# State-space steps of a four-layer tower: GpSimd makes the input products, VectorE the output products in halves

## The diff under test

GpSimd now makes the input products of states 1 to 15, each for both halves in one operation, as soon as the scans of two states earlier have freed the buffer; VectorE makes that of state 0. VectorE makes the output products, one operation of 128x576 per half, both behind the two scans of their state. The semaphores keep their meaning: `dbx_done` counts input products, `hc_done` output products, `scan_half` scans.

```diff
@@ gpsimd
             pool.sem_inc(sem("hc_done"), 2)
-            with pool.Fori(0, NS // 4) as i:
+            def input_of(i, n):
+
+                pool.wait_ge(sem(f"B{n}"), 16 * i + 16)
+                pool.wait_ge(sem("scan_half"), 8 * i + 2 * n)
+                nc.gpsimd.tensor_tensor(dBx[:, n % 2, :, :], dx[:, :, :], bcB[:, n:n + 1, :].to_broadcast([128, KD, T]),
+                                        ALU.mult).then_inc(sem("dbx_done"), 1)
+
+            pool.wait_ge(sem("dbx_done"), 1)
+            for n in range(1, 4):
+                input_of(0, n)
+            with pool.Fori(1, NS // 4) as i:
                 for n in range(4):
-                    pool.wait_ge(sem("scan_half"), 8 * i + (2 * n + 4))
-                    pool.wait_ge(sem("hc_read"), 4 * i + (n + 1))
-                    pool.wait_ge(sem(f"C{n}"), 16 * i + 16)
-                    nc.gpsimd.tensor_tensor(hC[:, n % 2, :, :], hs_[:, n % 2, :, :],
-                                            bcC[:, n:n + 1, :].to_broadcast([128, KD, T]), ALU.mult)\
-                        .then_inc(sem("hc_done"), 1)
+                    input_of(i, n)
@@ vector
-            def input_of(i, n):
-
-                dve.wait_ge(sem(f"B{n}"), 16 * i + 16)
-                if not (isinstance(i, int) and 8 * i + 2 * n == 0):
-                    dve.wait_ge(sem("scan_half"), 8 * i + 2 * n)
-                v.tensor_tensor(dBx[:, n % 2, :, :], dx[:, :, :], bcB[:, n:n + 1, :].to_broadcast([128, KD, T]), ALU.mult)\
-                    .then_inc(sem("dbx_done"), 1)
-
             def scan(i, n):
...
+            def output_of(i, n):
+                dve.wait_ge(sem(f"C{n}"), 16 * i + 16)
+                dve.wait_ge(sem("hc_read"), 4 * i + (n + 1))
+                for d in range(KD):
+                    dve.wait_ge(sem("scan_half"), 8 * i + (2 * n + d + 3))
+                    ins = v.tensor_tensor(hC[:, n % 2, d, :], hs_[:, n % 2, d, :], bcC[:, n, :], ALU.mult)
+                ins.then_inc(sem("hc_done"), 1)
+
             dve.wait_ge(sem("dA_zero"), KD)
-            input_of(0, 0)
-            with dve.Fori(0, NS // 4 - 1) as i:
+            dve.wait_ge(sem("B0"), 16)
+            v.tensor_tensor(dBx[:, 0, :, :], dx[:, :, :], bcB[:, 0:1, :].to_broadcast([128, KD, T]), ALU.mult)\
+                .then_inc(sem("dbx_done"), 1)
+            with dve.Fori(0, NS // 4) as i:
                 for n in range(4):
-                    input_of(i + (n + 1) // 4, (n + 1) % 4)
                     scan(i, n)
-            for n in range(4):
-                if n < 3:
-                    input_of(NS // 4 - 1, n + 1)
-                scan(NS // 4 - 1, n)
+                    output_of(i, n)
```

## The program it belongs to

```python
def _L1_attn_ref(x_in, W_in, W_x, W_dt, b_dt, A_log, D_param, W_out, ln_g, ln_b):
    xz = x_in @ W_in
    x, z = (xz[..., :D], xz[..., D:])
    proj = x @ W_x
    delta_raw = proj[..., :D]
    B_ssm = proj[..., D:D + N]
    C_ssm = proj[..., D + N:]
    delta = jax.nn.softplus(delta_raw @ W_dt + b_dt)
    A = -jnp.exp(A_log)
    dA = jnp.exp(jnp.einsum('bld,dn->bldn', delta, A))
    dBx = jnp.einsum('bld,bln->bldn', delta * x, B_ssm)

    def step(h, inp):
        dA_t, dBx_t, C_t = inp
        h = dA_t * h + dBx_t
        y_t = jnp.einsum('bdn,bn->bd', h, C_t)
        return (h, y_t)
    ...
    y = jnp.moveaxis(ys, 0, 1) + x * D_param
    y = y * jax.nn.silu(z) @ W_out
    ...
```

## The kernel as it stood

| | |
|---|---|
| time, median of 3 | 964.85 us (964.4 to 967.9) |
| profiled execution | 965.48 us, span 963.6 us |
| VectorE input products, 128x1152 (L1492) | 16 of 1358 ns |
| VectorE scans, 128x576 (L1500) | 32 of 1340 ns |
| GpSimd output products, 128x1152 (L1117) | 16 of 3488 ns |
| ScalarE exponentials (L973) | 32 of 731 ns |
| the states, from the first input product to the end of TensorE's last sum | 293.97 to 361.95 us |

### Profiler output for the unedited kernel

How to read it: one execution, slowest core, us unless ns; L and a number is a source line. 1 busy time by engine, 2 the same in 40 slices (tenths; PEclk the granted TensorE clock), 3 DMA queues, 4 the chain that set the end, 5 groups by cost and what they waited for, 6 DMA issues and landing times.

```text
span 963.6 us, 13337 instructions
## 1 busy us (share of the span) xinstructions
PE 703.8 (73%) x4550; PEld 576.8 (60%) x4550; DVE 371.4 (39%) x1064; ACT 257.0 (27%) x585; POOL 144.1 (15%) x109
## 2 busy tenths in 40 slices
PE   7656248999373563997294459999991468999997
PEld 5455237889242332675162347989990356999995
DVE  1334750000419978466642952111114533111113
ACT  1223104344143330345146411212210011122211
POOL 1000020000205980013100404000004004000004
PEclk9655658999596997698698669999996678999999
DMA  9500055887132620000200006799974006599962
GB/s 314 191 0 0 0 198 166 293 299 243 31 101 72 152 71 0 1 1 1 98 1 0 0 1 245 243 306 323 323 260 147 0 1 242 175 319 323 314 224 80
DMA packets 40175, 138.68 MB, mean 144 GB/s; under 512 B 5920, under 2 KB 20560, under 8 KB 28528
## 3 DMA queue, kind: packets, MB, share of 16 engines
q1 hardware_dynamic: 37264, 132.39, 41.4%
q0 software_dynamic: 2880, 5.90, 1.9%
HBM read 126.92 MB, written 11.35 MB: 143 GB/s over the span
## 4 chain that ended last, share of the span: by engine, by line
PE 61%; DVE 17%; DMA 6%; issue 6%; ACT 6%; POOL 3%; DVEq 0%; SPq 0%; ACTq 0%; POOLq 0%
PE PS L400 58%; DVE arena L1500 4%; DMA arena<-x_slots 2%; PE PS L409 2%; DMA arena<-w_moe 2%; POOL arena L1104 2%; DVE stats L1185 2%; PE PS L439 1%; DMA arena<-w_down 1%; DMA x_slots<-XH,posu 1%; DVE arena L1607 1%; DVE arena L1610 1%; DMA arena<-y_slots,posu 1%; POOL arena L1117 1%; DVE H L1375 1%
## 5 line engine op out<-in xcount | busy, mean ns | idle before, releaser
L400 PE MATMUL PS<-arena 128*128 128x128 f32 (+4 forms) x3328 | 412.4, 278 | 60.2 <-POOL arena L1133 22.1
L400 PEld LDWEIGHTS PS<-arena 128*128 128x128 f32 (+2 forms) x3328 | 365.7, 172 | 96.0 <-issue 37.6
L1331 DVE TENSOR_TENSOR arena<-arena,PS 128x384 f32<-128x384 f32 (+1 forms) x62 | 30.2, 488 | 204.6 <-ACT arena L850 204.6
L409 PE MATMUL PS<-ident,XH 96*128 96x96 f32 x96 | 17.5, 372 | 96.2 <-DVE XH L1195 96.2
L1104 POOL DMA_INDIRECT arena<-y_slots,posu x30 | 27.9, 930 | 377.6 <-DMA y_slots<-arena 369.4
L850 ACT ACTIVATE arena<-PS 128x384 f32<-128x384 f32 x62 | 30.4, 490 | 165.9 <-PE PS L400 165.9
L409 PEld LDWEIGHTS PS<-ident,XH 96*128 96x128 f32 x96 | 14.1, 204 | 100.7 <-DVE XH L1195 93.8
L400 PE MATMUL PS<-arena,ident 128*128 128x512 f32 (+1 forms) x128 | 40.4, 462 | 37.3 <-POOL arena L1117 37.3
L1117 POOL TENSOR_TENSOR arena<-arena 128x1152 f32<-128x1152 f32 x16 | 55.8, 3488 | 52.2 <-DVE arena L1500 51.4
L1343 DVE SCALAR_TENSOR_TENSOR H<-arena,wgt,H 96x256 f32<-96x256 f32 x30 | 14.3, 477 | 114.6 <-DMA arena<-y_slots,posu 114.0
L1093 POOL DMA_INDIRECT x_slots<-XH,posu x30 | 27.8, 927 | 200.6 <-DVE posu L1293 192.3
(11 more groups left out here) (247 smaller groups left out, 806.5 us busy)
## 6 DMA issues: line engine op xcount, KB each, us to landing
arena<-w_moe SPq DMA_DIRECT2D x31, 1152.0 KB, 6.1
arena<-w_moe SPq DMA_DIRECT2D x31, 1024.0 KB, 5.3
arena<-w_moe SPq DMA_DIRECT2D x24, 1026.0 KB, 6.6
arena<-bc_scratch SPq DMA_DIRECT2D x32, 288.0 KB, 3.8
arena<-x_slots SPq DMA_DIRECT2D x43, 128.0 KB, 2.5
y_slots<-arena SPq DMA_DIRECT2D x43, 128.0 KB, 5.2
wsh<-w_sh SPq DMA_DIRECT2D x1, 2176.0 KB, 8.9
wl_s<-w_l SPq DMA_DIRECT2D x1, 2048.0 KB
```

What stands on the lines that cost most here:

```text
L400: return nc.tensor.matmul(out_, l, r, start=start, stop=stop, skip_group_check=True)
L409: last = nc.tensor.transpose(o_, XH[:, j, 128 * d:128 * (d + 1)], ident[0:TT, 0:TT])
L1331: ins = v.tensor_tensor(hid_b[x][:, 0:full], sg_s[x][:, 0:full], PS[:, 2 * x + 1, 0:full], ALU.mult)
```

## Expected

VectorE was taken to bound the states before, with a period of about 3.9 us. Durations alone made a tie within 1 us; 14 waits of 2.5 us added 35 us, giving 1000 us, range 991 to 1006.

## On the chip

The kernel now needs 3.6% more time.

The changed kernel takes 998.69 us (median of 10 runs, 994.2 to 1005.83) against 965.36 us (10 runs, 962.53 to 970.91): a ratio of 1.0358, 95% interval 1.0325 to 1.0391. The ratio is that of the means of the ten runs, not of the medians (1.0345). It is slower by about 33 us.

A forecast was written before the change was run, and what follows sets the result against it.

The forecast's parts named there:

- The cause: Between VectorE's two queued half products of a state, the released GpSimd product goes in first; second half and next scans wait.
- The size of one wait: GpSimd's product holds up VectorE's second half product for about 2.5 us at the boundary between the halves.
- The number of waits: The wait happens behind states 0 to 13, as GpSimd has no product left after that: 14 x 2.5 = 35 us.
- The period: One state's scans, first half product, GpSimd's operation and second half product: 2.6 + 0.7 + 2.5 + 0.7 = 6.5 us.
- The small terms: By durations alone, a tie within 1 us: 16 times 0.1 us more, against savings ahead of first and behind last scan.
- The way back that was named: Strongest other way: VectorE's queued second half keeps GpSimd out, GpSimd still fits into 4.0 us; 964 us, no separate chance given.

## Looking back

### Why the prediction was right

The prediction was 1000 us with a range of 991 to 1006 and a chance of 0.78 for slower; 998.69 us was measured. Point by point:

- **The cause.** The change cuts VectorE's product of a state into two operations of 128x576 queued behind each other, just when a GpSimd operation that the scans have released is waiting. At the boundary between the two, GpSimd goes in for its whole operation, and VectorE's second half and the next scans stand behind it. In the changed kernel the two halves take 3.81 us instead of 1.40 us behind the scans of 14 of the 16 states. With the output product made in one operation, and everything else of the change in place, the kernel took 965.88 us, 1.000 times the kernel before (0.9979 to 1.0022). With the two halves kept and only GpSimd's start moved behind the second, it took 965.7 us (1.0014, 0.9986 to 1.0042). And the kernel before, given nothing but the split of its own VectorE product, took 1002.35 us in its one run. So the boundary with a GpSimd operation waiting at it is the main cause of the loss, 14 x 2.41 = 33.7 us; the exchange of the two engines' work costs nothing that these runs can tell from zero.
- **That the wait takes place at a boundary of queued operations.** It was read from one place of the trace before, where a VectorE product took 1.75 us in place of 0.68 (the median of its line) with a GpSimd operation beside it. It came true at every one of the 14 states where GpSimd had an operation waiting, and at neither of the last two. One place is thin ground, but it was not a chance event: at another place of the same trace a VectorE product of 128x576, the size that matters here, took 1.83 to 1.84 us in place of 0.76, three times.
- **The size of one wait.** Predicted 2.5 us, from a GpSimd product's 2.47 us behind the end of VectorE's; measured 3.81 - 1.40 = 2.41 us. With GpSimd's product cut in halves the wait was 1.20 us (one run): it is about as long as the one GpSimd operation that goes in.
- **The number of waits.** 14, predicted and seen: GpSimd makes the products of states 1 to 15, that of state 1 runs beside the first scans, and the other 14 are released behind the scans of states 0 to 13. 14 x 2.41 = 33.7 us, where 35 was predicted.
- **The period.** Predicted 6.5 us, measured 6.25. The prediction added operations at their durations on record (2.6 + 0.7 + 2.5 + 0.7), but the records of successive VectorE operations overlap by some 0.08 us at each of three places, and the wait was shorter by 0.1 us. The total was built on 14 waits and not on the period, so this did not reach it.
- **The small terms.** The sum counted 0.1 us more for each of 16 states (1.6), because VectorE makes two half products in place of a whole one. That did not come: from the start of the first scan to the end of the last took 60.16 us before and 93.92 after, 33.8 us more, and the 14 waits alone make 33.7. Two things cancel. A period of two halves without GpSimd is 3.83 us (383.00 to 386.83), 0.08 less than the 3.91 before and not 0.1 more; and the product saved ahead of the first scan isn't gone but comes back as a fifteenth product between the scans, where there were 14. At the ends the sum counted 1.3 us saved ahead of the first scan, and the traces show 1.0 (2.54 us from the first input product to the first scan before, 1.50 after); behind the last scan 5.3 us became 3.8 us: 1.5 us, where 1.2 was counted. Together 33.8 - 2.6 = 31.2 us, which is what the stage grew by. The prediction's terms make 35 + 1.6 - 2.5 = 34 us for it.
- **TensorE.** The prediction kept TensorE's sums hidden in the longer period, and they were, though they took 62.6 us in place of 40.4 at a mean granted clock of 0.62 in place of 0.89: VectorE never waited for them between the states.
- **The way back that was named.** By the prediction's count, had the queued second half kept GpSimd out, the time would have been 964 us. The two kernels without the wait come near that case, 965.7 us with GpSimd released behind the second half and 965.9 us with one output product: the change is then a tie with the kernel before. In them the stage is 0.3 and 1.4 us shorter, which the scatter of the whole kernel hides.

What doesn't quite close: the stage lengthened by 31.2 us, and the medians differ by 33.3 us. The two profiled executions differ by 27.9 us, as what lies ahead of the stage took 2.5 us less and what lies behind 0.8 us less. The runs of either kernel spread over 8 to 12 us, so the 2 us are not given a cause. The prediction's 34 us was 3 us above what the stage grew by, and that 1000 us lies within 1.3 us of the measured median owes something to this scatter: the mechanism and the number of waits are what it had right.

The Trainium skill, in SBUF — State Buffer, section "SBUF: two separate sides", says of the port pair that VectorE and GpSimd share that it is "an exclusive lock, not a bandwidth split", held for a whole instruction by the one that starts first, and that a VectorE operation with two SBUF inputs takes part in it. By that rule both directions of waiting here follow, and the traces agree: GpSimd's product took 2.62 us alone and 3.79 us when one VectorE product of 1.36 us ran first, and VectorE's half product took 0.74 us alone and 3.16 us when GpSimd ran first. That at the boundary it is GpSimd that starts first, and not VectorE's queued second half, is read from the traces: 14 of 14 times. The scans, which read one operand from PSUM, held up nobody: in the kernel with one output product GpSimd ran its last 2.48 us beside them, and they took 2.60 us as before.

### What to carry to other kernels

When VectorE and GpSimd both multiply SBUF tiles, count the boundaries between VectorE's operations at which a GpSimd operation stands ready, and price each at one whole GpSimd operation, not at a share of it. Make VectorE's work at such a place one operation, or release GpSimd behind the last one; either brought the whole 33 us back here. Where neither can be done, shorter GpSimd operations make the wait shorter in proportion (1.20 us in place of 2.41, in one run).

### What the runs showed of the hardware

- A VectorE operation already in the queue behind another doesn't keep its turn: at 14 of 14 boundaries the waiting GpSimd operation went first. In every meeting shown here the operation whose record starts earlier went first, and a place in VectorE's queue did not count: GpSimd's record starts at 301.98, that of the second half at 302.41. With GpSimd's product in halves (321.97 and 323.76) VectorE's second half (322.46) went in between the two. The record of the second VectorE operation starts 0.08 us before the first ends (302.41 against 302.49) and simply covers the wait, so the idle column shows 0.0 and the chain of waits names no GpSimd operation there; the wait is seen in the spread of one line's durations, 725/738/3166 ns.
- GpSimd's records hide their wait in the same way: the line's mean of 3003 ns holds about 0.4 us of standing behind the first half.
- With GpSimd released late, the end of its record reached 0.26 us into that of VectorE's first half and cost 0.14 us of most states. A collision that only just happens costs no more than the overlap, not a whole operation.
